# Degree count with sign stairs on ScalarE, and a first aggregate scaled on GpSimd, in a graph network kernel

## The diff under test

Three edits. In the degree count, 6 of the 14 columns of a block (`BTS`) no longer get one-hots of the low part on VectorE. ScalarE makes for each of them a stair, sign(j - 0.5 - low) for j from 0 to 128, in a bf16 row of 129; TensorE adds these into a second PSUM corner (`differences`), and `list_edges` turns the stairs back into counts by subtracting neighbours and halving. The constants of the stairs come from an iota on GpSimd, placed ahead of the other iotas of the block, and two operations on VectorE, placed ahead of its first one-hots. The last block of `gather_first` goes: the scaling by `dis` moves to GpSimd in `first_conv`, unit by unit (128 x 2 x 512 or 384), and the row of `dis` is loaded in two pieces, the first step's columns (448 KB) between `W1` and `W2`, the rest (2688 KB) behind `W2`. The wait for the store of the attention weights moves to the end of the block that issues it, and the copy of the attention sums to the head of `first_conv` on VectorE.

```diff
+BTS = 6
 def count_degrees(c):
-    tiles, places = part.take([2, BT, NT], BF16), part.take([2, BT, P], BF16)
+    tiles, places = part.take([2, BT, NT], BF16), part.take([2, BT - BTS, P], BF16)
+    stairs, upward, minus_low = part.take([2, BTS, P + 2], BF16), part.take([P + 2]), part.take([ET])
-    counts = c.psum[0:NT, 7, 0:P]
+    counts, differences = c.psum[0:NT, 7, 0:P], c.psum[0:NT, 7, P:2 * P + 1]
     def onehots(v, s, n):
         v.wait_ge(used, s * BLOCKS + n)
-        for out, dst, width in ((tiles, c.dst_high, NT), (places, c.dst_low, P)):
+        for out, dst, width, count in ((tiles, c.dst_high, NT, BT), (places, c.dst_low, P, BT - BTS)):
...
+        def stair_blocks(a, s, n):
+            a.wait_ge(used, s * BLOCKS + n)
+            for t in range(BTS):
+                last = a.activation(stairs[:, n % 2, t, 0:P + 1], upward[:, 0:P + 1], ACT.Sign,
+                                    bias=minus_low[:, ds((s * BLOCKS + n) * BT + BT - BTS + t, 1)])
+            last.then_inc(steps_made, 1)
         @block.vector
         def _(v):
+            v.wait_ge(stair_ready, 1)
+            v.tensor_scalar(upward, upward, 0.5, None, ALU.subtract).then_inc(stair_ready, 1)
+            v.tensor_scalar(minus_low, c.dst_low, -1.0, None, ALU.mult).then_inc(stair_ready, 1)
...
         def _(a):
+            a.wait_ge(stair_ready, 3)
             def step(s):
+                stair_blocks(a, s, 0)
+                stair_blocks(a, s, 1)
                 a.wait_ge(vec, s * PER + 3)
                 a.activation(rstd, rstd, ACT.Sqrt).then_inc(root, 1)
+                for n in range(2, 5):
+                    stair_blocks(a, s, n)
                 a.wait_ge(vec, s * PER + PER)
                 a.activation(c.x_all[:, ds(s * TS, TS), :], xn, ACT.Copy)
+                for n in range(5, BLOCKS):
+                    stair_blocks(a, s, n)
                 a.wait_ge(turned, s + 1)
...
                     pe.wait_ge(hot, s * BLOCKS + n + 1)
-                    for t in range(BT):
-                        last = pe.matmul(counts, tiles[:, n % 2, t, :], places[:, n % 2, t, :], start=False, stop=False,
-                                         skip_group_check=True)
+                    for t in range(BT - BTS):
+                        pe.matmul(counts, tiles[:, n % 2, t, :], places[:, n % 2, t, :], start=False, stop=False,
+                                  skip_group_check=True)
+                    pe.wait_ge(steps_made, s * BLOCKS + n + 1)
+                    for t in range(BTS):
+                        last = pe.matmul(differences, tiles[:, n % 2, BT - BTS + t, :], stairs[:, n % 2, t, 0:P + 1],
+                                         start=False, stop=False, skip_group_check=True)
                     last.then_inc(used, 1)
...
         def _(g):
+            g.iota(upward, pattern=[[1, P + 2]], base=0, channel_multiplier=0, allow_small_or_imprecise_dtypes=True
+                   ).then_inc(stair_ready, 1)
 def list_edges(c):
-            step.done(v.tensor_copy(counts, c.psum[0:NT, 7, 0:P]))
+            v.tensor_copy(stair_sums, c.psum[0:NT, 7, P:2 * P + 1]).then_inc(stair_steps, 1)
+            v.wait_ge(stair_steps, 1)
+            v.tensor_tensor(stair_counts, stair_sums[:, 1:P + 1], stair_sums[:, 0:P], ALU.subtract).then_inc(stair_steps, 1)
+            v.wait_ge(stair_steps, 2)
+            step.done(v.scalar_tensor_tensor(counts, stair_counts, 0.5, c.psum[0:NT, 7, 0:P], ALU.mult, ALU.add))
+            step.wait()
+            v.tensor_copy(c.psum[0:NT, 7, 0:P], counts)
 def gather_first(c):
             sp.dma_start(c.wkv_tab, wkv16.rearrange("p a b c -> p (a b c)")).then_inc(kept, 16)
+            sp.wait_ge(kept, 16)
...
-            sp.wait_ge(kept, 16)
-            sp.dma_start(c.agg[:, 2, :], c.dis_row.partition_broadcast(P)).then_inc(dis_loaded, 16)
...
-            v.tensor_copy(c.m0.rearrange(flat), side.sums)
-            v.wait_ge(dis_loaded, 16)
-            for k in range(2):
-                v.tensor_tensor(c.agg[:, k, :], c.agg[:, k, :], c.agg[:, 2, :], ALU.mult)
 def first_conv(c):
             sp.dma_start(w1T.rearrange("p a b -> p (a b)"), c.turned_part("L0_gnn_W1", 2 * H1 * P)).then_inc(loaded, 16)
+            sp.dma_start(c.agg[:, 2, 0:SS], c.dis_row[:, 0:SS].partition_broadcast(P)).then_inc(dis_loaded[0], 16)
             sp.dma_start(w2T.rearrange("p a b -> p (a b)"), c.turned_part("L0_gnn_W2", H1 * D)).then_inc(loaded, 16)
+            sp.dma_start(c.agg[:, 2, SS:NP], c.dis_row[:, SS:NP].partition_broadcast(P)).then_inc(dis_loaded[1], 16)
...
         def _(g):
+            def scale(s, h):
+                acc = c.agg[:, 0:2, columns(s, h)]
+                g.tensor_tensor(acc, acc, c.agg[:, 2:3, columns(s, h)].broadcast_to([P, 2, HALVES[h][1] * P]), ALU.mult
+                                ).then_inc(agg_scaled, 1)
+            g.wait_ge(dis_loaded[0], 16)
+            scale(0, 0)
+            scale(0, 1)
+            g.wait_ge(dis_loaded[1], 16)
+            with g.Fori(1, NS) as s:
+                scale(s, 0)
+                scale(s, 1)
+            g.wait_ge(agg_scaled, 2 * NS)
             g.memset(c.agg[:, 2, :], 0.0)
...
+                    elif h == 1:
+                        pe.wait_ge(sums_kept, 1)
+                    pe.wait_ge(agg_scaled, s * 2 + h + 1)
                     for m in range(H1):
...
+            v.tensor_copy(c.m0.rearrange("p a b -> p (a b)"), c.psum[:, 4, :]).then_inc(sums_kept, 1)
```

More of the change, by code:

```diff
@@ L1224, in count_degrees @@
     hot, used = c.sem("count_onehots"), c.sem("onehots_used")
+    stair_ready, steps_made = c.sem("count_stairs_ready"), c.sem("count_stairs_made")
     vec, root, turned, copied = c.sem("norm1_vec"), c.sem("norm1_root"), c.sem("norm1_turned"), c.sem("norm1_copied")
@@ L1227, in count_degrees @@
     MIDDLE = NS // 2
-    counts = c.psum[0:NT, 7, 0:P]
+    counts, differences = c.psum[0:NT, 7, 0:P], c.psum[0:NT, 7, P:2 * P + 1]
     def onehots(v, s, n):
         v.wait_ge(used, s * BLOCKS + n)
-        for out, dst, width in ((tiles, c.dst_high, NT), (places, c.dst_low, P)):
-            last = v.tensor_tensor(out[:, n % 2, :, :], c.iota16[:, 0:width].unsqueeze(1).broadcast_to([P, BT, width]),
-                                   dst[:, ds((s * BLOCKS + n) * BT, BT)].unsqueeze(2).broadcast_to([P, BT, width]),
+        for out, dst, width, count in ((tiles, c.dst_high, NT, BT), (places, c.dst_low, P, BT - BTS)):
+            last = v.tensor_tensor(out[:, n % 2, :, :], c.iota16[:, 0:width].unsqueeze(1).broadcast_to([P, count, width]),
+                                   dst[:, ds((s * BLOCKS + n) * BT, count)].unsqueeze(2).broadcast_to([P, count, width]),
                                    ALU.is_equal)
@@ L1292, in _ @@
         def _(pe):
+            pe.matmul(differences, c.zeros[:, 0:NT], c.zeros[:, 0:1].broadcast_to([P, P + 1]), start=True, stop=False,
+                      skip_group_check=True)
             pe.matmul(counts, c.zeros[:, 0:NT], c.zeros[:], start=True, stop=False, skip_group_check=True
@@ L1356, in list_edges @@
     counts, countsT, node = part.take([P])[0:NT, :], part.take([NT]), part.take([NT])
+    stair_sums, stair_counts = part.take([P + 1])[0:NT, :], part.take([P])[0:NT, :]
+    stair_steps = c.sem("stair_steps")
     pairs = []
@@ L1779, in gather_first @@
     c.constants.end(16)
[L1780 to L1784, removed]
-            sp.wait_ge(kept, 16)
-            sp.dma_start(c.agg[:, 2, :], c.dis_row.partition_broadcast(P)).then_inc(dis_loaded, 16)
-        @block.vector
-        def _(v):
-            v.tensor_copy(c.m0.rearrange(flat), side.sums)
-            v.wait_ge(dis_loaded, 16)
-            for k in range(2):
-                v.tensor_tensor(c.agg[:, k, :], c.agg[:, k, :], c.agg[:, 2, :], ALU.mult)
 def fold_attention(c):
@@ L1861, in first_conv @@
     loaded, ready, kept = c.constants.sem, c.sem("conv1_h1_ready"), c.sem("conv1_h1_kept")
+    dis_loaded = [c.sem(f"conv1_dis_loaded{n}") for n in range(2)]
+    agg_scaled, sums_kept = c.sem("conv1_agg_scaled"), c.sem("conv1_attention_sums_kept")
     def columns(s, h):
```

## What the kernel has to compute

```python
xl = x @ W.T
deg = jax.ops.segment_sum(ones, col, num_segments=n_nodes)     # edges and self loops by destination
dis = jnp.where(deg > 0, deg ** (-0.5), 0.0)
norm = dis[row] * dis[col]
msg = xl[row] * norm[:, None]
h = jax.ops.segment_sum(msg, col, num_segments=n_nodes)
```

## Where the time went without the edit

| what | us |
|---|---|
| time, median of 3 runs | 3913.05 (3907.21 to 3926.09) |
| the profiled execution, its own time | 3914.52 |
| its span in the profile | 3912.5 |
| TensorE busy | 2895.7 (74%) |
| VectorE busy | 2438.1 (62%) |
| ScalarE busy | 1150.3 (29%) |
| GpSimd busy | 1600.9 (41%) |

### Its profile

How to read it: one execution, slowest core, us unless ns; L and a number is a source line. 1 busy time by engine, 2 the same in 40 slices (tenths; PEclk the granted TensorE clock), 3 DMA queues, 4 the chain that set the end, 5 groups by cost and what they waited for, 6 DMA issues and landing times. The chain is left out here.

```text
span 3912.5 us, 65256 instructions
## 1 busy us (share of the span) xinstructions
PE 2895.7 (74%) x20538; PEld 2100.6 (54%) x20539; DVE 2438.1 (62%) x7299; ACT 1150.3 (29%) x2487; POOL 1600.9 (41%) x1642
## 2 busy tenths in 40 slices
PE   2552588886897878838478887128999996897898
PEld 1450355554484545528467776017777774666454
DVE  6965788866344444346854444768878872777544
ACT  1202122332240011103223333134444431342654
POOL 1001577764005777722012222657777762333000
PEclk9665688999998899868679998559999997998999
DMA  4103344444014554444312222564444434111000
GB/s 143 71 32 117 115 139 137 157 151 146 11 53 162 160 162 149 141 149 141 133 52 64 64 64 90 179 219 128 131 125 128 131 101 155 38 38 51 17 23 28
DMA packets 234860, 420.22 MB, mean 107 GB/s; under 512 B 33861, under 2 KB 174585, under 8 KB 229403
## 3 DMA queue, kind: packets, MB, share of 16 engines
q0 software_dynamic: 70848, 193.16, 17.0%
q1 hardware_dynamic: 149186, 168.67, 12.9%
q10 hardware_dynamic: 14620, 55.77, 3.9%
HBM read 317.69 MB, written 99.78 MB: 107 GB/s over the span
## 5 line engine op out<-in xcount | busy, mean ns | idle before, releaser
L1155 POOL DMA_INDIRECT scr<-xn_table,src_i x476 | 454.4, 955 | 185.1 <-issue 162.2
L1155 POOL DMA_INDIRECT scr<-h_table,src_i x392 | 372.8, 951 | 326.8 <-issue 325.6
L1155 POOL DMA_INDIRECT xnT<-xn_table,src_i x392 | 376.2, 960 | 258.0 <-issue 222.3
L1000 PE MATMUL psum<-scr 128*128 128x128 f32 (+1 forms) x3472 | 353.0, 258 | 90.6 <-issue 79.8
L1000 PEld LDWEIGHTS psum<-scr 128*128 128x128 f32 (+1 forms) x3472 | 329.9, 154 | 134.0 <-issue 98.2
L2659 POOL DMA_INDIRECT scr<-xn_table,scr x106 | 100.9, 952 | 390.5 <-PE psum L2736 324.5
L2750 PE MATMUL psum<-scr,xnT 128*128 128x128 f16 x2544 | 201.7, 235 | 64.8 <-issue 60.3
L1007 DVE SCALAR_TENSOR_TENSOR agg<-psum,agg 128x256 f32 (+1 forms) x196 | 95.3, 486 | 235.1 <-PE psum L994 215.1
L2750 PEld LDWEIGHTS psum<-scr,xnT 128*128 x2544 | 179.6, 104 | 83.2 <-issue 69.5
L3949 PE MATMUL psum<-scr 128*128 128x512 f16 (+2 forms) x1197 | 207.7, 327 | 16.6 <-ACT scr L3887 9.8
L781 ACT ACTIVATE scr<-scr,agg 128x128 f16<-128x128 f16 x510 | 186.3, 397 | 90.5 <-DVE scr L764 84.1
(11 more groups left out here) (504 smaller groups left out, 6707.6 us busy)
## 6 DMA issues: line engine op xcount, KB each, us to landing
adjacency_table<-agg ACTq DMA_DIRECT2D x13, 1568.0 KB, 6.2
scr<-adjacency_table ACTq DMA_DIRECT2D x13, 1568.0 KB, 7.4
expert_results<-scr SPq DMA_DIRECT2D x106, 128.0 KB, 1.7
scr<-xnT_table SPq DMA_DIRECT2D x98, 128.0 KB, 2.7
xnT<-xnT_table SPq DMA_DIRECT2D x2, 5376.0 KB, 22.7
agg<-in_L_ffn_W SPq DMA_DIRECT2D x16, 512.0 KB, 9.7
scr<-xn_table,src_i POOLq DMA_INDIRECT x476
x_table<-scr SPq DMA_DIRECT2D x14, 512.0 KB, 3.1
```

The costliest lines, as they stand in the source:

```text
L1000: last = pe.matmul(bank[b][:, s, :], lhs, hot[:, hot_b, t, :], start=(t == 0 and n == 0), stop=(t == CT - 1 and n == pieces - 1))
L1155: g.indirect_dma_start(out=rows[:, u, t, :], out_offset=None, in_=table, in_offset=bass.IndirectOffsetOnAxis(ap=index(t), axis=0)).then_in ...
```

## Forecast, written ahead of the run

No engine fills the span; barriers cut it into phases, VectorE bounding the count and TensorE idling 31.58 us in the block that goes. -22 + 0.9 + 3 - 23.2 = -41.3 gave 3872 us, range 3855 to 3892.

## On the chip

Run time went down by 1.2%.

| | before | after |
|---|---|---|
| time, median (4 runs each) | 3912.44 us (3907.21 to 3926.09) | 3864.09 us (3856.09 to 3873.49) |
| ratio, 95% interval | | 0.9877 (0.9859 to 0.9895): 41 to 55 us less |
| profiled execution, its span | 3914.52, 3912.5 | 3873.49, 3871.7 |
| GpSimd, ScalarE, VectorE busy | 1600.9, 1150.3, 2438.1 | 1626.2, 1251.0, 2374.1 |

What follows compares the result with a forecast made beforehand.

Steps and rivals of the forecast that it cites:

- the count: Degree count: fewer one-hot columns on VectorE gain 22 us over all steps and ends, bounds -32 to -8.
- the wait for the store: Aggregation's head: SP holds the block's end until the attention weights' store lands; end slips 0 to 4.2 us, taken +3.
- the block that goes: Convolution's start: 31.58 us without TensorE work replaced by a start at 8.4 us, so -23.2 (22.2 to 24.2).
- The ordinary step: Degree count: a step falls from 27.5 to 22.7 us, 4.8 gained, five times.
- the late iota: Count's start: VectorE waits for GpSimd's new iota and starts 8.9 us late; the first step still gains 0.4.
- the wait behind the transposes: Ordinary count step: VectorE's block 7 waits 1.7 us for TensorE, whose transposes stand between blocks 4 and 5.
- the weights' step: Count step behind TensorE's 7.88 us of turning weights: VectorE waits 5.5 us, step 28.2 against 29.7, 1.5 gained.
- the later store: Count's end: ScalarE copies the last transposes behind block 7's stairs, so the last store lands later, 3.7 us lost.
- Stairs: Degree count on ScalarE: six Sign operations cost 1.7 to 2.3 us a block, taken as 1.9.
- The rival of table loads: Count: Sign needs its own table, two loads of 1.283 us each step, step near 27, 3900; ScalarE the pace, 0.09.
- The list phase: List phase: one copy ahead of TensorE's transpose becomes three operations with waits, and one more follows: +0.9 (0.5 to 1.3).
- the smaller of the two slips: Aggregation: VectorE's start slips some 2.2 us against 4.1 for every engine; the smaller counts more for the end, +3.

Runs made afterwards that it cites:

- e3: Changed kernel with the stairs' rising row made on VectorE from existing column numbers, so no wait for GpSimd's iota: 3863.66 us, ratio 0.9856.
- e7: Changed kernel with half of a step's transposes behind block 4 and half behind block 5, instead of all behind block 4: 3857.01 us, ratio 0.9866.
- e6: Changed kernel with ScalarE's copies of the transposed rows put ahead of its stairs of block 7 instead of behind: 3865.36 us, ratio 0.9859.
- e9: Changed kernel with 8 of 14 columns as stairs instead of 6: 3877.81 us, ratio 0.992.
- e8: Changed kernel with both pieces of the dis row ahead of the two weights in the queue: 3874.99 us, ratio 0.9913.
- e10: Changed kernel with the scaling products of the convolution's first pass moved from GpSimd to VectorE: 3865.14 us, ratio 0.9891.
- b1: Changed kernel with VectorE making the stairs' input without GpSimd's iota, and transposes split behind blocks 4 and 5: 3846.29 us, ratio 0.9847.
- e1: Count and list phase as in the changed kernel, the last two functions (gather_first, first_conv) as before: 3889.61 us, ratio 0.9924.
- b3: b1 with the convolution's scaling products on VectorE as in e10: 3849.10 us, ratio 0.9841.
- b2: b1 with the last transposed copies ahead of block 7's stairs and the weights turned behind the fourth step's first two blocks: 3850.14 us, ratio 0.9856.

## Review

### Why the prediction was right

The forecast was 3872 with a sum of -41.3; measured are -48 at the median (41 to 55) and -46.4 by the marks. The direction and the two places were right; the count and the wait for the store were mis-sized, by 4.0 and 2.7 us the same way, the block that goes and the pass, which the sum didn't have, by 0.8 each the other way.

**The count: -22 forecast, -26.0 measured.** By first one-hots: the first step gained 1.6 us (33.35 with the late start, against 34.95; 0.4 of it lies ahead of the count, where VectorE ended sooner in this execution), the fourth 2.2 (27.65 against 29.82), the five ordinary ones 25.7 (112.1 us in all), and the tail lost 3.5. Forecast were 0.4, 1.5, 24 and -3.7. The ordinary step was the largest miss: 22.4 us, with a wait behind the transposes of 0.5 to 2.0 us, 1.3 in the mean, and not always 1.7. Its size follows the transposes, here in the second step (wait 0.45 us) and the third (1.52), timeline of TensorE:
```profile
106.87 1.75 PE L1337 MATMUL psum<-ident,agg 128*128 128x128 f32 x14
...
128.60 2.67 PE L1337 MATMUL psum<-ident,agg 128*128 128x128 f32 x14
```
In all seven steps the wait is shorter than the transposes by 1.15 to 1.30 us. The granted clock was 1.00 during the first of these two and 0.63 in the mean during the second, which began at the lower level; the sum had 2.62 us from one step of before. In the first step, GpSimd hindered the normalising by 2.2 us and not 3, and VectorE's preparations overlapped. The mechanism held at every point: the late iota (e3: 10.8 us), the wait behind the transposes (e7: 5.7), the weights' step, VectorE's wait 5.36 us for 5.5, and the later store (e6: 2.7 at the tail).

**Stairs: 1.9 us a block forecast, 1.87 measured**, so 0.31 us a Sign in the mean, between the two rows that bounded it. The Trainium skill ("ScalarE: Activation LUTs", What ACT_TABLE_LOAD costs) would give an estimated 1.86 us; the trace agrees. The rival of table loads was half there: two loads in each of the first three steps, none in the last four, though Sign and root alternate there as well (before, too, has its three loads in the first three steps, which are a loop of their own in the program). They were hidden: of the ordinary steps those with loads take 21.6 and 22.7 us, those without 21.8 to 23.1. e9 shows how near that was.

**The list phase: +0.9 forecast, +0.8 measured.**

**The wait for the store: +3 forecast, +0.3 measured** in the profile of after. The step that failed is the last one, that the smaller of the two slips reaches the end. GpSimd's first gather did slip by some 3 us and VectorE's first work by 1.4, but the phase is not tied to its head: by the 41st sum the slip had gone. The 3 us that eight other executions lose appear only behind the 41st sum; there the forecast's number would have come out, but not by its mechanism.

**The block that goes: -23.2 forecast, -22.4 measured.** The first product came 8.4 us after the first issue, as forecast; the missing 0.8 is the end of the phase, where 1.47 us lie between last sum and first issue instead of 0.71 (956.04 to 956.75), which the sum left out. e8 and e10 confirm the order of landings: row's piece, GpSimd's 2.4 us, the weights shortly before that ends.

**What the sum didn't have: +0.8 in the pass itself.** See below; e10 takes it back. The Trainium skill's rule against elementwise products on GpSimd ("GPSIMD Engine Reference", Engine selection: some twice VectorE's time) would, if that time lay on the path, have made the term -7. It didn't; what moving them to VectorE gave back is 2.2 us from the first issue to the end of the pass (e10).

### What to carry to other kernels

Work moved to an idle engine pays until that engine's own busy time reaches the old bound's. Read it step by step and not per kernel: here ScalarE was busy for 20.5 of 21.6 us in a step with two table loads and for 18.1 of 21.8 in one without, and two more stairs a block took back 8 us of the count's 26. After such a move look at the first instruction of the engine that prepares constants, and at in-order work between two buffers of a pair: here these two were worth another 15.7 us of the count (b1), by numbers that already existed and by halving one run of transposes. A slip at the head of a long phase with deep buffers need not reach its end, so compare it at several points on the way, not at head and end alone.

### What the runs showed of the hardware

TensorE's first unit in the convolution was slower with GpSimd's products beside it. By stretches: the first 4 us from the first product and the next 5, of after, then of e10 (the last three columns are clock, DMA share and GB/s):
```profile
941.07:945.07 4.00, 4.00 (x5) 1.81 (x6) 0.00 (x0) 0.00 (x0) 1.62 (x1) 0.50 1.00 430
945.07:950.07 5.00, 5.00 (x11) 2.06 (x10) 0.00 (x0) 0.00 (x0) 3.54 (x2) 0.87 0.01 3
```
```profile
943.95:947.95 4.00, 4.00 (x6) 1.82 (x7) 0.73 (x1) 0.00 (x0) 0.00 (x0) 0.59 1.00 430
947.95:952.95 5.00, 5.00 (x14) 2.24 (x13) 1.32 (x2) 0.11 (x1) 0.00 (x0) 1.00 0.29 119
```
The granted clock is 0.50, the lower of its two levels (1.2 GHz), through the first 4 us of after and reaches 1.00 (2.4 GHz) within the next 5; in e10 it rises within the first 4. Before, after 32.42 us of idling and with no GpSimd beside it, the same stretches had 0.56 and 1.00, in e8, after 16.48 us of idling and with GpSimd, 0.50 and 0.84. From the first product to the end of the statistics a kernel takes 89.9 to 90.1 us in the four kernels without GpSimd's products (before, e1, e10, b3) and 90.8 to 91.1 in the ten with them. That the clock rises later with GpSimd busy is seen, not explained; DMA traffic is not what goes with it, as its share in the first 4 us is 1.00 in e10 and 0.00 in e8.

GpSimd's gap without a wait ahead of its first operation in the count (12.19 us before, 12.25 after) stays whatever that operation is, the new iota or the old ones as in b1 and b2. In every kernel it follows a reduction over partitions (in after at 50.38, 1.47 us), which no run moved; its cause stays open.
